# Linear attention's state products as plain fp32 matmuls on single operands instead of fp32r matmuls on split halves

### What is the reference?

```python
def _L0_attn_ref(hidden_states, Wq, Wk, Wv, Wo, bo):      # 32 heads of 64, S = 512
    q = relu(proj(Wq)); k = relu(proj(Wk)); v = proj(Wv)
    kv = einsum('bhsd,bhse->bhde', k, v)                  # keys by values: the state, 64 x 64 a head
    qkv = einsum('bhsd,bhde->bhse', q, kv)                # queries by state
    key_sum = k.sum(axis=2)
    normalizer = clip(einsum('bhsd,bhd->bhs', q, key_sum), 1e-06, None)[..., None]
    return (qkv / normalizer) @ Wo + bo                   # heads side by side again

# FFN branch: rmsnorm, causal softmax attention (16 heads of 16), rmsnorm, MoE of 8 experts, top 2
x = x + _L0_attn_ref(xn, ...) + _L0_ffn_ref(xn, ...)      # xn = layernorm(x)
```

### What does the change do?

`k`, `q`, `v` and `kv` become one fp32 tensor each. `k` and `q` are written by ScalarE alone and `v` by VectorE alone. The state of a chunk is one step of 8 matmuls of 130 columns into one bank, and VectorE copies the two diagonal halves of it out with two instructions; the step `kh`, `kv_rest` and `kv_sum` are gone. An `o` step is 2 matmuls. `SCHEDULE` is the old one with every `kh` and every second `kv` left out. The expert blocks' `hT` gets its own tensor of two slots instead of four slots in the memory of `k` and `q`.

```diff
-    "k": "pe act dve", "v": "pe act dve", "q": "pe act dve", "kv": "pe act dve", "kh": "act dve", "o": "pe dve",
+    "k": "pe act", "v": "pe dve", "q": "pe act", "kv": "pe dve", "o": "pe dve",
...
-        kq = parts("kq", [P, 2 * NT * CW])
...
-        v_both = sb("v", [P, NT, 2, HC, VW], F32R)
...
-        kv = parts("kv", [P, CP, 2 * VW])
+        k = sb("k", [P, NT, CW])
+        q = sb("q", [P, CP, S])
+        hT = parts("hT", [P, TOP, IC, P])
+        v = sb("v", [P, NT, HC, VW])
+        kv = sb("kv", [P, CP, 2 * VW])
...
                 elif kind == "kv":                       # PE
-                    for t in range(NT):
-                        for a in ((0, 1) if t < NT - 1 else (1, 0)):
-                            left = k[a][:, t, p * P:(p + 1) * P]
-                            if a == 0:
-                                last = nc.tensor.matmul(to[:, 0:4 * VW], left, v_both[:, t, :, heads, :],
-                                                        start=t == 0, stop=t == NT - 1)
-                            else:
-                                last = nc.tensor.matmul(to[:, 0:2 * VW], left, v_both[:, t, 0, heads, :],
-                                                        start=False, stop=False)
+                    for p in range(CP):
+                        for t in range(NT):
+                            last = nc.tensor.matmul(to[:, p * 2 * VW:(p + 1) * 2 * VW], k[:, t, p * P:(p + 1) * P],
+                                                    v[:, t, 2 * p:2 * p + 2, :], start=t == 0, stop=t == NT - 1)
                 elif kind == "o":                        # PE
                     for p in range(CP):
-                        last = products(to[:, p * 2 * VW:(p + 1) * 2 * VW], lambda a, _: q[a][:, p, s[2] * P:(s[2] + 1) * P],
-                                        lambda b, _: kv[b][:, p, :], 1)
+                        last = nc.tensor.matmul(to[:, p * 2 * VW:(p + 1) * 2 * VW], q[:, p, s[2] * P:(s[2] + 1) * P],
+                                                kv[:, p, :], start=True, stop=True)
...
-                elif kind == "kv":                       # ACT
-                    last = copy(kv_rest[:, s[2], :], src[:, 2 * VW:4 * VW])
-                elif kind == "kh":
-                    last = copy(kv[0][:], kv_sum[:])
...
                 elif kind == "v":                        # DVE
-                    last = rest(v[1][:, at, :, 0:LD], src.rearrange("p (t h d) -> p t h d", t=2, h=HC), v[0][:, at, :, 0:LD])
+                    last = nc.vector.tensor_copy(v[:, at, :, 0:LD], src.rearrange("p (t h d) -> p t h d", t=2, h=HC))
                 elif kind == "kv":                       # DVE
                     for n in range(2):
                         rows, at = slice(LD * n, LD * (n + 1)), VW * n
-                        last = nc.vector.tensor_tensor(kv_sum[rows, s[2], at:at + VW], src[rows, at:at + VW],
-                                                       kv_rest[rows, s[2], at:at + VW], ALU.add)
-                elif kind == "kh":
-                    last = rest(kv[1][:], kv_sum[:], kv[0][:])
+                        both = src[rows, 0:CP * 2 * VW].rearrange("p (c n) -> p c n", c=CP)
+                        last = nc.vector.tensor_copy(kv[rows, :, at:at + VW], both[:, :, at:at + VW])
```

More of the change, by code:

```diff
@@ L72 @@
 SCHEDULE = """
[L73 to L81, removed]
+    k v v k q S kv E q S T T o E W W o o W o S AV T T k E oT k oT S T T W E v v AV AV W W S T T E W kv k S T E AV T q
+    q S T T W k W E v v S AV T T o o E AV S o E o T T kv AV S T AV E oT k S T T T E oT q q S ew y AV AV E S W T T E T
+    T v S E y AV AV W S W T T T E T k W AV S T T E W AV o o o S o E v T S T AV T T E kv S AV T E W T k S oT oT E AV q
+    q T S T AV T T W E k o W S o W o o E AV AV S T T v E v T T S AV oT T E T oT AV kv S T T E q AV S AV T y E S T T y
+    E T AV S T E T k W AV S W T T E k q S AV T T AV E v v S T T W E o o W o AV S o AV T E T T T kv AV W AV W W foT q
+    foT q oT oT ws W yf yf o rms o o o xm v v k mT mT oT oT ws k logits y rank ew ws y top q ew scatter scatter kv q v
+    scatter k scatter v scatter k scatter scatter scatter o o W ws o o kv ws q q oT oT W jT o o o o G jT U oT oT G jT
+    ws hT y y U ew ew places ws ws dn hT ws res ws ws G dn jT jT U ew ws put ws G hT U ew ws dn ws put ew hT ws put
 """
@@ L93, in order @@
         "W": [("W", c + (j < 3), j) for c in chunks for j in range(len(PIECES)) if 0 < c + (j < 3) < CH],
-        **{s: [(s, c, n) for c in chunks for n in range(2)] for s in ("k", "v", "q", "kv", "oT")},
-        "kh": [("kh", c) for c in chunks],
+        **{s: [(s, c, n) for c in chunks for n in range(2)] for s in ("k", "v", "q", "oT")},
+        "kv": [("kv", c) for c in chunks],
         "o": [("o", c, t) for c in chunks for t in tiles],
@@ L223, in chunk_weight @@
             return Wa[a][:, at:at + PW].rearrange("p (c n) -> p c n", c=DC)
-        kq = parts("kq", [P, 2 * NT * CW])
-        k = [t[:, 0:NT * CW].rearrange("p (t n) -> p t n", t=NT) for t in kq]
-        q = [t[:, NT * CW:2 * NT * CW].rearrange("p (c s) -> p c s", c=CP) for t in kq]
-        hT = [t[:].rearrange("p (n c s) -> p n c s", n=NT, c=IC) for t in kq]
-        v_both = sb("v", [P, NT, 2, HC, VW], F32R)
-        v = [v_both[:, :, a] for a in range(2)]
-        kv_rest = sb("kv_rest", [P, CP, 2 * VW])
-        kv_sum = sb("kv_sum", [P, CP, 2 * VW])
-        kv = parts("kv", [P, CP, 2 * VW])
+        k = sb("k", [P, NT, CW])
[3 more added lines that the diff above has]
+        kv = sb("kv", [P, CP, 2 * VW])
         norm = sb("norm", [P, 2, HC])
@@ L326, in program @@
         stacks_in = [sem(f"stacks_in{b}") for b in range(2)]
-        CONSTANTS, CONST_IN = 25, 64
+        CONSTANTS, CONST_IN = 24, 64
         class Waits:
@@ L437, in _ @@
             pool.memset(mask[:], 0.0).then_inc(constants, 1)
-            for part, one in zip(v, (1.0, 0.0)):
-                pool.memset(part.bitcast(F32)[:, :, :, LD:VW], one).then_inc(constants, 1)
-            pool.memset(kv_sum[:], 0.0).then_inc(constants, 1)
+            pool.memset(v[:, :, :, LD:VW], 1.0).then_inc(constants, 1)
+            pool.memset(kv[:], 0.0).then_inc(constants, 1)
             pool.memset(vf[:, :, :, :, FD:FD + 1], 0.0).then_inc(constants, 1)
             pool.memset(zeros[:], 0.0).then_inc(constants, 1)
-            pool.wait_ge(constants, 8)
+            pool.wait_ge(constants, 7)
             pool.memset(vf[:, :, :, 0, FD:FD + 1], 1.0).then_inc(constants, 1)
@@ L602, in step @@
                 elif kind == "kv":
-                    w.on("dve", ("k", s[1], 1))
+                    w.on("act", ("k", s[1], 1))
                     w.on("dve", ("v", s[1], 1))
-                    p = s[2]
-                    heads = slice(2 * p, 2 * p + 2)
-                    for t in range(NT):
-                        for a in ((0, 1) if t < NT - 1 else (1, 0)):
-                            left = k[a][:, t, p * P:(p + 1) * P]
-                            if a == 0:
-                                last = nc.tensor.matmul(to[:, 0:4 * VW], left, v_both[:, t, :, heads, :],
-                                                        start=t == 0, stop=t == NT - 1)
-                            else:
-                                last = nc.tensor.matmul(to[:, 0:2 * VW], left, v_both[:, t, 0, heads, :],
-                                                        start=False, stop=False)
+                    for p in range(CP):
+                        for t in range(NT):
+                            last = nc.tensor.matmul(to[:, p * 2 * VW:(p + 1) * 2 * VW], k[:, t, p * P:(p + 1) * P],
+                                                    v[:, t, 2 * p:2 * p + 2, :], start=t == 0, stop=t == NT - 1)
                 elif kind == "o":
-                    w.on("dve", ("q", s[1], 1))
-                    w.on("dve", ("kh", s[1]))
+                    w.on("act", ("q", s[1], 1))
+                    w.on("dve", ("kv", s[1]))
                     for p in range(CP):
-                        last = products(to[:, p * 2 * VW:(p + 1) * 2 * VW], lambda a, _: q[a][:, p, s[2] * P:(s[2] + 1) * P],
-                                        lambda b, _: kv[b][:, p, :], 1)
+                        last = nc.tensor.matmul(to[:, p * 2 * VW:(p + 1) * 2 * VW], q[:, p, s[2] * P:(s[2] + 1) * P],
+                                                kv[:, p, :], start=True, stop=True)
                 elif kind == "oT":
@@ L721, in step @@
                     w.on("dve", ("ws", j, 2))
-                    last = products(to[:, 0:D], lambda a, c: hT[a][:, j % NT, c, :], lambda b, c: down(b, j)[:, c, :], IC)
+                    last = products(to[:, 0:D], lambda a, c: hT[a][:, j % TOP, c, :], lambda b, c: down(b, j)[:, c, :], IC)
                 last.then_inc(progress["pe"], 1)
@@ L785, in step @@
                     last = copy(vf[:, at, :, 0, 0:FD], src.rearrange("p (t h d) -> p t h d", t=2, h=FH))
-                elif kind in ("k", "v"):
+                elif kind == "k":
```

(39 more changed lines are left out.)

### What does the profiler show before the change?

How to read it: one execution, slowest core, us unless ns; L and a number is a source line. 1 busy time by engine, 2 the same in 40 slices (tenths; PEclk the granted TensorE clock), 3 DMA queues, 4 the chain that set the end, 5 groups by cost and what they waited for, 6 DMA issues and landing times.

```text
span 373.3 us, 5808 instructions; the slowest of 8 cores (365.6 to 373.3 us)
## 1 busy us (share of the span) xinstructions
PE 306.6 (82%) x2253; PEld 265.7 (71%) x2253; DVE 261.0 (70%) x517; ACT 197.7 (53%) x385; POOL 128.0 (34%) x116
## 2 busy tenths in 40 slices
PE   1378538499999999999999999889988967778760
PEld 0268426488888888888988999878967756667650
DVE  4336616268787597778568998376598999999940
ACT  1534206387656575755466571245574775666530
POOL 5013200422300140230035401731365667776722
PEclk9998859899999999999999999969988999999897
DMA  7619999636992020120012120743377998899222
GB/s 120 190 58 238 123 122 125 144 94 188 137 152 66 30 85 31 31 84 2 2 56 87 54 116 16 254 103 128 125 223 216 318 274 268 255 271 290 29 30 28
DMA packets 23419, 48.17 MB, mean 129 GB/s; under 512 B 6368, under 2 KB 13536, under 8 KB 21472
## 3 DMA queue, kind: packets, MB, share of 16 engines
q1 hardware_dynamic: 18688, 21.18, 28.5%
q0 software_dynamic: 4704, 26.63, 24.4%
HBM read 40.02 MB, written 7.78 MB: 128 GB/s over the span
## 4 chain that ended last, share of the span: by engine, by line
PE 60%; DVE 13%; DMA 10%; SPq 7%; issue 3%; ACT 3%; POOL 3%; POOLq 0%; ACTq 0%
PE ring L548 38%; DMA raw_a<-wa 6%; DVE Wa_lo L891 5%; PE scores L646 5%; PE ring L655 4%; SPq L375 4%; PE ring L611 3%; PE scores L649 3%; DMA out<-raw_a,number_of 2%; PE ring L555 2%; PE mixed L669 2%; DVE kstack L891 2%; DMA raw_r<-wr 2%; POOL kstack L522 1%; ACT Wa_hi L734 1%
## 5 line engine op out<-in xcount | busy, mean ns | idle before, releaser
L482 POOL TENSOR_TENSOR Wa_lo<-raw_a,Wa_hi 128x512 fp32r<-128x512 f32 x32 | 41.0, 1292 | 169.0 <-ACT Wa_hi L734 168.9
L734 ACT ACTIVATE pv<-ring 128x512 f16<-128x512 f32 (+4 forms) x66 | 26.6, 443 | 30.6 <-PE ring L655 25.9
L548 PE MATMUL ring<-Wa_hi,xT_hi 128*128 128x256 f32 x128 | 38.1, 298 | 5.4 <-POOL Wa_lo L482 4.7
L734 ACT ACTIVATE kq_hi<-ring 128x512 fp32r<-128x512 f32 x47 | 28.1, 599 | 24.6 <-PE ring L548 18.9
L531 POOL DMA_INDIRECT out<-raw_a,number_of x15 | 29.5, 1964 | 24.9 <-DMA out<-raw_a,number_of 21.6
L548 PE MATMUL ring<-Wa_lo,xT_hi 128*128 128x256 f32 x128 | 36.7, 287 | 0.0
L548 PE MATMUL ring<-Wa_hi,xT_lo 128*128 128x256 f32 x128 | 36.7, 286 | 0.0
L990 DVE TENSOR_REDUCE minus_max<-scores 128x2 f32<-128x1024 f32 (+3 forms) x32 | 26.2, 818 | 13.9 <-PE scores L649 13.6
L734 ACT ACTIVATE sc<-scores,minus_max 128x512 f32<-128x512 f32 (+3 forms) x64 | 30.3, 530 | 8.7 <-DVE minus_max L990 8.6
L646 PE MATMUL scores<-kstack,qstack 64*128 64x512 f32 (+3 forms) x64 | 26.9, 420 | 9.6 <-DMA kstack<-stack_store 8.5
L994 DVE TENSOR_TENSOR pv<-ring,pv 128x512 f16<-128x512 f32 (+3 forms) x64 | 28.6, 482 | 7.6 <-ACT pv L734 7.4
(11 more groups left out here) (245 smaller groups left out, 981.8 us busy)
## 6 DMA issues: line engine op xcount, KB each, us to landing
raw_a<-wa SPq DMA_DIRECT2D x32, 256.0 KB, 2.9
raw_e<-we POOLq DMA_DIRECT2D x3, 1536.0 KB
pv<-we POOLq DMA_DIRECT2D x3, 1536.0 KB
tokens<-we POOLq DMA_DIRECT2D x2, 1536.0 KB
qstack<-stack_store SPq DMA_DIRECT2D x16, 128.0 KB, 13.5
kstack<-stack_store SPq DMA_DIRECT2D x16, 128.0 KB, 14.8
x_places<-zeros SPq DMA_DIRECT2D x1, 1920.0 KB
raw_a<-x_places SPq DMA_DIRECT2D x15, 128.0 KB, 3.9
```

Source lines behind the costliest of these rows:

```text
L482: last = nc.gpsimd.tensor_tensor(chunk_weight(1, c, j).rearrange("p c n -> p (c n)"), raw_a[:, j, :], chunk_weight(0, c, j).rearrange("p c ...
L548: last = nc.tensor.matmul(to, left(a, c), right(b, c), start=n == 0, stop=n == len(pairs) - 1)
L734: return nc.scalar.activation(to, src, func, **kw)
```

### What were the times without the change?

| what | value |
|---|---|
| median of 3 runs | 380.63 us (376.7 to 956.33) |
| the profiled execution's own time | 375.22 us |
| its span, slowest core (all cores) | 373.3 us (365.6 to 373.3) |
| PE busy | 306.6 us, 82%, 2253 matmuls |
| PEld (weight loads) busy | 265.7 us, 71% |
| DVE busy | 261.0 us, 70%, 517 instructions |
| ACT busy | 197.7 us, 53%, 385 instructions |
| POOL busy | 128.0 us, 34% |
| chain that ended last | PE 60%, DVE 13%, DMA 10%, SPq 7% |

### Did it help?

The kernel now needs 3.2% less time.

| what | before | after |
|---|---|---|
| median of 10 runs each | 378.45 us | 366.84 us |
| ratio, 95% interval | 1 | 0.9684 [0.9636, 0.9733] |
| the profiled execution's own time | 375.22 us | 367.97 us |
| its span, slowest core (all cores) | 373.3 us (365.6 to 373.3) | 366.2 us (358.5 to 366.2) |
| PE busy, instructions | 306.6 us, 2253 | 300.4 us, 2189 |

The kernel is faster by 3.2%, or 11.6 us between the medians. The profiled pair differs by 7.3 us only; the execution of before that was profiled was a good one for that kernel. Some executions of either kernel run slower, the cores of one die over 1% longer at a lower granted clock, and the ratios here leave them out while the medians hold all, so that the two can differ; the second trace of the kernel after is of such an execution, and after routing only its other die, cores 0 to 3, is read.

A forecast was written before the change was run, and what follows sets the result against it. The prediction took TensorE to bound the kernel where the change acts. It took 6.7 us from TensorE's products plus 2 us from shortened waits, 8.7 us off 380.6, for about 372 us, range 363 to 392.

The forecast's parts named there:

- a plain fp32 product costs two slots: In the o steps and state on TensorE, each plain fp32 matmul takes two instruction slots, 0.23 us; held the likeliest.
- the slow case: Each plain fp32 matmul takes four slots, 0.46 us, a chunk 7.36 us, the kernel 397 us; slower by over 2%: 0.22.
- the weight load paces the instruction: Split o-step and state matmuls on TensorE seem paced by instruction with weight load, 0.115 and 0.118 us each.
- keys by values hardly change: A chunk's state on TensorE goes from 16 matmuls to 8, from 1.88 to 1.84 us.
- Seven chunks at 0.96 us, 6.7 us: TensorE's o steps and state together lose 0.96 us a chunk; chunk 0 is not counted, its stretch waits for transfers.
- what VectorE and ScalarE lose pays almost nothing: From 110 to 200 us, where TensorE is busy without a gap, removing their low-half, split and copy work pays almost nothing.
- the waits it shortens: Last chunk's VectorE links, 0.69 and 0.35 us, go and similar waits around 200 us shorten, in all 2 us.

### Why was the prediction right, and where its sum was short?

Predicted were 372 us, 8.7 us less than before, in the range 363 to 392, and faster by over 2% as the likeliest case. Measured were 366.84 us at a ratio of 0.9684 [0.9636, 0.9733], 11.6 us less. The direction held, and so did the price of the plain product on TensorE. The sum was 2.9 us short, and the work that leaves VectorE and ScalarE, which was held to pay almost nothing, is worth several us.

The gain has two causes, which overlap. The one that was predicted is TensorE's time in the product of queries by state. A chunk's `o` steps took 24 instructions of 0.115 us with split operands and take 16 of 0.119 us in plain fp32, 0.9 us less a chunk. With that product alone changed, and VectorE and ScalarE left with all their work, the ratio to before was 0.9828 [0.9715, 0.9941]; with both products changed and nothing else, 0.9765 [0.9626, 0.9905] and 0.9772 [0.9686, 0.9858] in two calls, 8.9 and 8.7 us. The other cause is the rest of the change: less work for VectorE and ScalarE, in a shorter list of steps. The whole change with two transposes added to each `o` step, which gives TensorE its old number of instructions there, had 0.9718 [0.9662, 0.9774] in one call and 0.9832 [0.9702, 0.9961] in another, 10.8 and 6.4 us. Neither half is shown to be the larger one by these times.

Point by point:

- **That a plain fp32 product costs two slots.** The prediction held two slots, 0.23 us, likeliest and four slots, 0.46 us and 397 us in all, the strongest way to a slower kernel. The trace of after records each such matmul as two instructions 0.112 to 0.119 us apart, so two slots was right and the slow case did not come. With 195 columns instead of 130 an instruction took 0.165 us instead of 0.112, so that a product costs 2 x 0.165 / 195 = 1.7 ns a column, near four times the 0.23 us / 512 = 0.45 ns a column at which the 512-column fp32r matmuls follow each other. The Trainium skill, "FP8 and Floating Point Precision", TensorE Precision Notes, has true FP32 take four passes through the array; the runs agree in columns.
- **That the weight load paces the instruction.** The prediction said so of the split products, and the spacings nearly fit it: fp32r matmuls of 256 columns start 0.120 us apart and of 130 columns 0.112 us. The Trainium skill, "TensorE: Matmul & The Clock Gate", LDWEIGHTS, gives P / 1.2 ns, by an estimate 107 ns for 128 weight columns; the 0.112 us are near it, though no run here separates the weight load from another cost of each instruction. To carry the same slot over to the plain product was lucky: at 195 columns it is paced by its columns, and at 130 columns that price, 130 x 0.165 / 195 = 0.110 us an instruction, happens to be the same as the slot.
- **That keys by values hardly change (1.88 to 1.84 us a chunk).** Measured 1.79 us, and with that product alone the kernel was the same, 0.9979 [0.9894, 1.0065]. Right.
- **Seven chunks at 0.96 us, 6.7 us.** A chunk's saving measured 0.95 us where TensorE is full, 0.86 in the `o` steps and 0.09 in the state. What both products alone gave, 8.7 us with 3.3 either way in the narrower call, holds the 6.7, so this term is not shown to be off. The traces place less: 3.5 us in the attention stretch (from the first state step after 75 us to the last scores, where TensorE is full), which went from 112.7 to 109.1 us, and 1.7 us on an average core between routing and the first expert block. Between the second norm and routing the saved instructions pay nothing: on a core at full clock TensorE is busy 14.2 us instead of 15.1 and waits 1.4 us instead of 0.7 for VectorE's normalized rows, and the stretch is 15.6 us long against 15.8. The rest of that gain was not located.
- **That what VectorE and ScalarE lose pays almost nothing, with the waits it shortens 2 us in all.** Added to the products it is worth about 3 us by the ratios (0.9684 and 0.9698 against 0.9765 and 0.9772), with some 4 us of uncertainty either way; without TensorE's saving it is worth 6.4 to 10.8 us, as said above, which the prediction did not allow for. For the attention stretch the prediction was right, and more than that: with TensorE's products alone it takes 109.1 us, with the whole change 109.8, and the trace of after shows a 0.60 us wait of TensorE for the softmax there. After routing the lighter work pays, on an average core and on the slow ones most: the stretch there takes 43.3 us on average before, 41.5 with the products alone, 40.1 with the whole change but the saving in the `o` steps, and 39.9 with all of it, and on the longest core 47.5, 46.0 to 46.3, 43.6 and 42.8 us. The prediction read the chain of one core and left out 3.0 us in it after routing in which TensorE waits without a named cause. Other cores do not have this wait, and the metric takes the slowest core.

The two halves overlap: in one call the products alone gave 8.7 us, the rest without the saving in the `o` steps 10.8, and the whole change 11.5. Of the 11.6 us the traces place 6.2, those of an average core in the attention stretch and after routing; where the rest lies was not found. Over the executions compared the median core gained 8.0 us and the slowest core's excess over it fell from 6.6 to 3.4 us. Why the stretch after routing shrinks with VectorE's and ScalarE's work, how much of that is the shorter list of steps instead, and what ScalarE waits for there, is not shown.

### What carries over to other kernels?

Compare a plain fp32 product with the three fp32r products of split halves at its own number of columns. Here the split one cost 3 x 0.112 us at 130 columns and 3 x 0.120 us at 256, and the plain one 1.7 ns a column, so they meet near 0.336 / 0.0017, some 200 columns, an estimate from these runs. Below that plain fp32 should be cheaper, and it frees the engines that make the halves. Where the state product already did with two instructions what takes three (hi and lo side by side), only 0.5 us was to be won in the attention stretch. When work leaves an engine that isn't the bottleneck, look at all stages and at all cores, the slowest above all: here it paid next to nothing where TensorE is full and 3.2 us on an average core in the next stage.

### What was not expected of the hardware?

- In each of ten traces one core or more of the eight takes 4.9 to 7.9 us longer between routing and the first expert block than the shortest core of the same kernel. In eight of them the slowest core of all is one of these: ScalarE starts on the last chunk's keys after a wait of 3.7 to 7.6 us with no releaser in the profile, and TensorE idles 3 to 5 us.
- TensorE's granted clock falls after that idle time: in one trace of the kernel before it was 1.00 until the wait ended, 0.50 some 2 us later and 1.00 again from 256 us on. Of the 6.4 us that this core lost, TensorE was busy for 3.4, with the same instructions.
- The attention stretch, at full clock and filled by TensorE, repeats within 0.2 us over 8 cores and from trace to trace, while whole runs of one kernel spread over several us. A stretch like that resolves 0.5 us (the state product alone: 112.7 to 112.2 us) where the timed ratio has an interval of 0.9% either way.
